# First norm, layer border and last norm taken in parts, with ScalarE sharing the scaling and copies

### Which function is being tuned?

```python
x = hidden_states                                   # (2, 512, 256) f32, H = 256
x = x + layernorm(attn(layernorm(x)))               # gated delta rule, 16 key heads, 32 value heads
x = x + layernorm(ffn(layernorm(x)))
def layernorm(x, eps=1e-5):                         # over the last axis, no weight
    return (x - mean(x)) / sqrt(var(x) + eps)
def attn(x):
    qkvz = x @ W_qkvz; ba = x @ W_ba                # W_ba gives beta and the decay g of each value head
    ...                                             # conv of 4 taps, silu, chunked delta rule
    return rmsnorm(core * silu(z)) @ W_out
def ffn(x):
    probs = softmax(x @ router_w); w, idx = top_k(probs, 2); w = w / sum(w)
    y_e = (silu(x @ w_gate[e]) * (x @ w_up[e])) @ w_down[e]      # e = 0..7, hidden width 128
    shared = (silu(x @ sw_gate) * (x @ sw_up)) @ sw_down         # hidden width 256
    return sum_e combine[:, e] * y_e + shared
```

### What was edited?

The first norm runs by halves: statistics, root and scaling of units 0 to 3, then of 4 to 7, and GpSimd's other constants move behind the two roots; ScalarE makes the two first-half copies of `xnT`. At the border, VectorE norms chunks 0 to 2 (six units) before it takes the last chunk's sum, then chunk 3 (two units). It sums X + acc * rstd only and leaves the shift (-mean * rstd) out, since the second norm does not see it; ScalarE adds the shift to X after the second feed-forward tile. ScalarE scales for the second norm unit by unit, TensorE transposes each unit as it comes, and ScalarE makes six of the eight copies. `acc` is no longer cleared: the first weighing writes it. The two halves of the shared tile add up in PSUM and VectorE adds them once without a weight. The last norm goes by four pairs of units, VectorE doing statistics, ScalarE scaling, and each pair has a sum and a store of its own.

```diff
-PRO_NORM, PRO_ABS, PRO_G, PRO_DVE = 2, 12, 14, 19
-PRO_POOL, PRO_ACT = 3 + 3 + 5 + E + 7 + 1, 5
+PRO_NORM, PRO_ABS, PRO_G, PRO_DVE = 3, 12, 14, 19
+PRO_EARLY = 3 + 2
+PRO_POOL, PRO_ACT = PRO_EARLY + 4 + 6 + E + 7 + 1, 7
 CONV_STEPS, BASE_STEPS, RR_STEPS, K_STEPS = 2 * 8, 2 * BLK - 4, 2, 2
 
 MASKED = -1e30
-EP_NORMS, EP_XN2, EP_EXP, EP_COMB = (2, 7, 37), 9, 15, 35
+EP_PART, EP_XN2, EP_EXP, EP_COMB, EP_LAST = 7, 16, 18, 38, 4
 
...
-            sp.wait_ge(s["layer_done"], 1)
-            sp.dma_start(of, X).then_inc(s["out_stored"], 16)
-            sp.wait_ge(s["out_stored"], 16)
-
-
-        def norm(dve, steps, src, dst, pool_wait, second_half=None):
-            for u in range(UNITS):
-                if u == CH and second_half:
-                    dve.wait_ge(second_half, 16)
-                t = dve.bn_stats(stats[:, u], src[:, u])
-            steps.did(t)
+            for g in range(4):
+                sp.wait_ge(s["layer_done"], g + 1)
+                sp.dma_start(of[:, 2 * g:2 * g + 2], X[:, 2 * g:2 * g + 2]).then_inc(s["out_stored"], 16)
+            sp.wait_ge(s["out_stored"], 64)
+
+
+        def rstd_of(po, steps, dst, var, half):
+            steps.did(po.tensor_scalar(dst, var, 1.0, LN_EPS, ALU.mult, ALU.add))
             steps.wait()
-            for u in range(UNITS):
-                t = dve.bn_aggr(moments[:, u], stats[:, u])
-            k = steps.did(t)
-            pool_wait()
-            for u in range(UNITS):
-                t = dve.tensor_scalar(dst[:, u], src[:, u], moments[:, u, 0:1], rstd[:, u:u + 1],
-                                      ALU.subtract, ALU.mult)
-                if u % CH == CH - 1:
-                    steps.did(t)
-            return k
-
-        def rstd_of(po, steps):
-            steps.did(po.tensor_scalar(rstd[:], moments[:, :, 1], 1.0, LN_EPS, ALU.mult, ALU.add))
-            steps.wait()
-            steps.did(po.tensor_tensor(rstd[:], rstd[:], minus_half[:, 0:UNITS], ALU.pow))
+            steps.did(po.tensor_tensor(dst, dst, half, ALU.pow))
...
+            assert st_.k == PRO_EARLY, st_.k
+            for hf in range(2):
+                po.wait_ge(s["pro_dve"], PRO_NORM * hf + 2)
+                rstd_of(po, st_, rstd[:, hf * CH:(hf + 1) * CH], moments[:, hf * CH:(hf + 1) * CH, 1],
+                        minus_half[:, 0:CH])
...
             ep = Steps(po, s["ep_pool"])
-            for done in EP_NORMS:
-                po.wait_ge(s["ep_dve"], done)
-                rstd_of(po, ep)
-
+
+            def first_norm(part, lo, hi):
+
+                def of(t):
+                    return t.rearrange("p (b c) -> p b c", b=B)[:, :, lo:hi]
+
+                for k, mo, rs in ((2, moments, rstd), (6, moments2, rstd2)):
+                    po.wait_ge(s["ep_dve"], part * EP_PART + k)
+                    rstd_of(po, ep, of(rs[:]), of(mo[:, :, 1]), of(minus_half[:, 0:UNITS]))
+
+            first_norm(0, 0, CH - 1)
+            first_norm(1, CH - 1, CH)
+            for g in range(4):
+                po.wait_ge(s["ep_dve"], EP_COMB + EP_LAST * g + 3)
+                rstd_of(po, ep, rstd[:, 2 * g:2 * g + 2], moments[:, 2 * g:2 * g + 2, 1], minus_half[:, 0:2])
...
-            pe.wait_ge(s["pro_pool"], PRO_POOL)
+            pe.wait_ge(s["pro_pool"], PRO_EARLY)
             for hf in range(2):
-                pe.wait_ge(s["pro_dve"], PRO_NORM + 1 + hf)
+                pe.wait_ge(s["pro_dve"], PRO_NORM * (1 + hf))
...
-            pe.wait_ge(s["pro_dve"], PRO_NORM + 6)
+            pe.wait_ge(s["pro_act"], 3)
             wba = U2[:, 0, :].rearrange("p (k c) -> p k c", k=KT)
             for u in range(UNITS):
+                if u == CH:
+                    pe.wait_ge(s["pro_dve"], 2 * PRO_NORM + 2)
...
-                pe.wait_ge(s["ep_dve"], EP_XN2 - 1 + hf)
-                for k in range(KT):
-                    for i in range(4):
-                        mm = pe.transpose(bank[2 * k + hf][:, i * P:(i + 1) * P], lin_x()[:, hf * 4 + i, k * P:(k + 1) * P],
-                                          ident[:])
-                    mm.then_inc(s["ep_pe"], 1)
-            pe.wait_ge(s["ep_dve"], EP_XN2 + 4)
+            ready = 0
+            for part in (range(0, CH - 1), range(CH - 1, CH)):
+                for c in part:
+                    for u in (c, CH + c):
+                        ready += 1
+                        pe.wait_ge(s["x2_normed"], ready)
+                        for k in range(KT):
+                            mm = pe.transpose(bank[2 * k + u // CH][:, c * P:(c + 1) * P], lin_x()[:, u, k * P:(k + 1) * P],
+                                              ident[:])
+                mm.then_inc(s["ep_pe"], 1)
+            pe.wait_ge(s["ep_act"], 6)
+            pe.wait_ge(s["ep_dve"], EP_XN2)
...
-            down(FT - 2, 0)
-            down(FT - 1, 1)
+            for g in range(4):
+                pe.wait_ge(s["f_h"], (FT - 1) * 2 + g // 2 + 3)
+                pe.wait_ge(s["f_y"], (FT - 2) * 4 + g + 1)
+                for x_ in range(2):
+                    u = 2 * g + x_
+                    for i in range(2):
+                        mm = pe.matmul(bank[4 + g][:, x_ * H:(x_ + 1) * H], hT[i][:, u * P:(u + 1) * P],
+                                       w_down_of[i], start=(i == 0), stop=(i == 1))
+                mm.then_inc(s["f_down"], 1)
...
+            for k in range(KT):
+                a.wait_ge(s["pro_filled"], k + 1)
+                pa.did(a.activation(xnT[:, k, 0:S], bank[2 * k][:], ACT.Copy))
...
+            def second_norm(part, lo, hi):
+
+                a.wait_ge(s["ep_dve"], EP_PART * (part + 1))
+                for c in range(lo, hi):
+                    for u in (c, CH + c):
+                        a.activation(lin_x()[:, u], X[:, u], ACT.Identity, scale=rstd2[:, u:u + 1],
+                                     bias=shift2[:, u:u + 1]).then_inc(s["x2_normed"], 1)
+
+            second_norm(0, 0, CH - 1)
+            a.wait_ge(s["ep_pe"], 1)
+            for k in range(KT):
+                for hf in range(2):
+                    ea.did(a.activation(xnT[:, k, hf * S:hf * S + (CH - 1) * P], bank[2 * k + hf][:, 0:(CH - 1) * P],
+                                        ACT.Copy))
+            second_norm(1, CH - 1, CH)
+            a.wait_ge(s["ep_pe"], 2)
+            for hf in range(2):
+                ea.did(a.activation(xnT[:, 0, hf * S + (CH - 1) * P:(hf + 1) * S], bank[hf][:, (CH - 1) * P:S], ACT.Copy))
             a.wait_ge(s["ep_dve"], EP_EXP)
             ea.did(a.activation(probs, logits, ACT.Exp))
             for e in range(FT):
@@ -1080,6 +1118,14 @@
 
                     a.wait_ge(s["f_gu"], e * 2 + b + 1)
                     a.activation(thf[:, b], bank[2 * b][:], ACT.Silu).then_inc(s["f_silu"], 1)
+                if e == 1:
+                    for u in range(UNITS):
+                        a.activation(X[:, u], X[:, u], ACT.Identity, bias=shift1[:, u:u + 1]).then_inc(s["x2_shifted"], 1)
+            for g in range(4):
+                a.wait_ge(s["ep_dve"], EP_COMB + EP_LAST * (g + 1))
+                for u in (2 * g, 2 * g + 1):
+                    a.activation(acc[:, u], acc[:, u], ACT.Identity, scale=rstd[:, u:u + 1], bias=shift2[:, u:u + 1]
+                                 ).then_inc(s["x3_normed"], 1)
...
-            def pool_first():
-                d.wait_ge(s["pro_pool"], PRO_POOL + 2)
-            d.wait_ge(s["x_half_loaded"], 16)
-            norm(d, pr, x_first, flat8, pool_first, s["x_loaded"])
-            for q in range(4):
-                d.wait_ge(s["pro_filled"], q + 1)
-                k, hf = q % 2, q // 2
-                pr.did(d.tensor_copy(xnT[:, k, hf * 512:(hf + 1) * 512], bank[2 * k + hf][:]))
+            for hf in range(2):
+                d.wait_ge(s["x_loaded" if hf else "x_half_loaded"], 16)
+                at = slice(hf * CH, (hf + 1) * CH)
+                for u in range(hf * CH, (hf + 1) * CH):
+                    t = d.bn_stats(stats[:, u], x_first[:, u])
+                pr.did(t)
+                pr.wait()
+                for u in range(hf * CH, (hf + 1) * CH):
+                    t = d.bn_aggr(moments[:, u], stats[:, u])
+                pr.did(t)
+                pr.wait()
+                d.wait_ge(s["pro_pool"], PRO_EARLY + 2 * hf + 2)
+                for u in range(hf * CH, (hf + 1) * CH):
+                    t = d.tensor_scalar(flat8[:, u], x_first[:, u], moments[:, u, 0:1], rstd[:, u:u + 1],
+                                        ALU.subtract, ALU.mult)
+                pr.did(t)
+            for k in range(KT):
+                d.wait_ge(s["pro_filled"], 3 + k)
+                pr.did(d.tensor_copy(xnT[:, k, S:2 * S], bank[2 * k + 1][:]))
...
+            def first_norm(n, lo, hi):
+
+                def part(t):
+                    return t.rearrange("p (b c) -> p b c", b=B)[:, :, lo:hi]
+
+                units = [b * CH + c for c in range(lo, hi) for b in range(B)]
+                for c in range(lo, hi):
```

(134 more changed lines are left out.)

### What does the profiler show before the change?

How to read it: one execution, slowest core, us unless ns; L and a number is a source line. 1 busy time by engine, 2 the same in 40 slices (tenths; PEclk the granted TensorE clock), 3 DMA queues, 4 the chain that set the end, 5 groups by cost and what they waited for, 6 DMA issues and landing times.

```text
span 1303.3 us, 26213 instructions
## 1 busy us (share of the span) xinstructions
PE 1181.9 (91%) x9720; PEld 901.1 (69%) x9720; DVE 991.5 (76%) x2385; ACT 707.9 (54%) x1632; POOL 388.0 (30%) x424
## 2 busy tenths in 40 slices
PE   6759999999999999999999999999999997939994
PEld 4438686777777777777677868686868686825553
DVE  4868888888888979797978787979787875464446
ACT  1655757575666667566666666666566653411110
POOL 2412333333333242424233333233333222320000
PEclk9879999999999999999999999999999998878998
DMA  1330211212020303030303030303030103100100
GB/s 56 93 73 18 43 48 27 64 17 70 18 73 17 73 17 73 16 74 18 74 13 79 9 82 9 82 9 83 9 81 10 33 10 84 31 1 13 37 25 33
DMA packets 173293, 55.30 MB, mean 42 GB/s; under 512 B 108304, under 2 KB 173072, under 8 KB 173168
## 3 DMA queue, kind: packets, MB, share of 16 engines
q1 hardware_dynamic: 173168, 53.62, 17.6%
HBM read 46.11 MB, written 7.47 MB: 41 GB/s over the span
## 4 chain that ended last, share of the span: by engine, by line
PE 54%; DVE 30%; ACT 11%; issue 2%; POOL 1%; SPq 1%; DMA 0%; POOLq 0%; DVEq 0%; ACTq 0%
DVE yv L1161 10%; PE bank L620 9%; PE bank L609 6%; PE bank L838 5%; PE bank L667 5%; PE bank L653 5%; DVE prod L1216 5%; PE bank L683 4%; PE bank L697 3%; PE bank L706 3%; PE bank L592 3%; DVE ublk L1219 3%; ACT v L916 3%; PE bank L595 3%; ACT yqk L890 2%; PE bank L731 2%
## 5 line engine op out<-in xcount | busy, mean ns | idle before, releaser
L468 POOL TENSOR_TENSOR Xm<-Xm,gz 128x512 f32<-128x512 f32 x64 | 82.8, 1294 | 295.1 <-DVE Xm L1296 194.8
L1161 DVE SCALAR_TENSOR_TENSOR yv<-bank,convT,yv 128x511 f32<-128x511 f32 (+2 forms) x192 | 140.2, 744 | 32.7 <-ACT yv L884 28.1
L436 POOL TENSOR_TENSOR dec<-dec,below 128x1024 f32<-128x1024 f32 x32 | 75.0, 2363 | 282.4 <-DMA dec<-decay_rows 282.4
L1161 DVE SCALAR_TENSOR_TENSOR yqk<-bank,convT,yqk 128x511 f32<-128x511 f32 (+2 forms) x192 | 141.8, 747 | 6.5 <-ACT yqk L884 2.0
L731 PE MATMUL bank<-Wo,xT 128*128 128x256 f32 x512 | 123.6, 384 | 23.3 <-ACT xT L980 12.9
L609 PE MATMUL bank<-xnT,Wqk 128*128 128x512 f32 x256 | 124.1, 611 | 8.7 <-DVE yv L1161 8.7
L609 PE MATMUL bank<-xnT,Wv 128*128 128x512 f32 x256 | 124.2, 620 | 2.4 <-DVE attn L1197 2.4
L731 PEld LDWEIGHTS bank<-Wo,xT 128*128 128x128 f32 x512 | 92.3, 190 | 48.2 <-DVE acc L1329 22.2
L620 PE MATMUL bank<-Wz,xnT 128*128 128x256 f32 x512 | 121.3, 380 | 0.0
L620 PEld LDWEIGHTS bank<-Wz,xnT 128*128 128x128 f32 x512 | 95.2, 191 | 11.6
L1269 DVE SCALAR_TENSOR_TENSOR w_<-bank,scal,v 128x128 f32<-128x128 f32 x192 | 54.1, 345 | 64.5 <-PE bank L667 64.5
(11 more groups left out here) (178 smaller groups left out, 2464.2 us busy)
## 6 DMA issues: line engine op xcount, KB each, us to landing
dec<-decay_rows SPq DMA_DIRECT2D x32, 512.0 KB, 6.3
Wqk<-L_attn_W_qkvz_dram SPq DMA_DIRECT2D x16, 256.0 KB, 7.5
Wv<-L_attn_W_qkvz_dram SPq DMA_DIRECT2D x16, 256.0 KB, 2.8
Wz<-L_attn_W_qkvz_dram SPq DMA_DIRECT2D x16, 256.0 KB, 3.1
Wo<-L_attn_W_out_dram SPq DMA_DIRECT2D x16, 256.0 KB, 3.3
raw_blocks<-nmat SPq DMA_DIRECT2D x128, 16.0 KB, 1.7
nblk<-raw_blocks SPq DMA_DIRECT2D x16, 128.0 KB, 2.0
inv_blocks<-tblk SPq DMA_DIRECT2D x16, 128.0 KB, 1.7
```

Of the source, the lines that this page charges most:

```text
L436: po.tensor_tensor(rows, rows, below[:].unsqueeze(1).to_broadcast([P, M // 2, P]), ALU.add).then_inc(s["masked"], 1)
L468: po.tensor_tensor(by_chunk(core, c), by_chunk(core, c), by_chunk(gz, c), ALU.mult).then_inc(s["x_gated"], 1)
L1161: t = d.scalar_tensor_tensor(y_[:, back:], ring_a[j % 4][:, 0:S - back], tap_of(TAPS - 1 - back, h, j), y_[:, back:], ALU.mult, ALU.add)
```

### How long did it take before?

| | us |
|---|---|
| median of 3 runs | 1306.37 (1302.29 to 1308.71) |
| profiled execution, its own time | 1305.05 |
| span of the profile | 1303.3 |
| TensorE busy in the span | 1181.9 (91%) |
| VectorE busy | 991.5 (76%) |
| first norm: rows land, 8 transposes of the first half begin | 4.58, 12.44 |
| border: last `acc` sum ends, transposes begin, gate-up begins | 1152.2, 1171.98, 1181.0 |
| end: last norm's statistics begin, store issued | 1288.05, 1298.51 |

### Did it help?

The edit saved 0.7% of the run time.

The changed kernel took 1296.72 us (median of 5, 1292.97 to 1298.05) against 1302.83 us for the kernel before (median of 5, 1301.91 to 1308.71). The ratio is 0.993, with a 95% interval of 0.991 to 0.995, so it is faster by some 9 us, between 6.5 and 12. (The medians lie 6.1 us apart, the means of the five runs, 1304.42 and 1295.78, 8.6.) The profiled execution took 1298.05 us with a span of 1296.3, against 1305.05 with a span of 1303.3.

The account below looks back on a forecast made before the run. TensorE was taken to bound the loop and feed-forward tiles, with the change acting where it waits or has ended. Border 8.2, tail 4.3 and first norm 0.8 sum to 13.3 us, so 1293 us, range 1288 to 1299.

Parts of the forecast that it names:

- 8.2 at the border: Layer border: the router's earlier start removes 8.9 us, less 0.7 for TensorE's low clock under gate-up, net 8.2.
- 4.3 at the end: Kernel's tail: last norm by four pairs, store issued near 1296.0, a quarter of the bytes landing in about 3.0; removes 4.3 us.
- 0.8 in the first norm: First norm by halves: gate matmuls start at about 16.1 us in place of 16.9, a gain of 0.8 us.
- The border's chain: Layer border: six units' norms end near 1159, chunk 3's near 1165.4, router starts near 1167.5 in place of 1176.4; removes 8.9 us.
- The clock's term: Border into gate-up: piecemeal transposes may leave TensorE's clock at half for longer under gate-up, costing 0.7 us.
- strongest counter-case: Sixteen heads: the prologue's new timing costs 0.8 us in each, giving 1306 us; no separate chance, slower overall 0.01.

### Why was the prediction right, and where its steps were off?

The forecast was 1293 us, 13.3 us faster, from three sums: 8.2 at the border, 4.3 at the end, 0.8 in the first norm. The measured time, 1296.72 us, lies in the range of 1288 to 1299, and the direction is right; the ratio of 0.993 (0.991 to 0.995) is worth about 9 us, some two thirds of the gain that was forecast. That the time lands in the range owes something to the base: the forecast started from 1306.37 us, and the kernel before took 1302.83 when it was timed beside the changed one; from there the same 13.3 us would give 1289.5, and a range moved as far would end at 1295.5, below the measured time. With the sixteen heads set aside the two traces give 9.8 us: 5.9 at the border, 3.8 at the end, nothing in the first norm.

**The main cause of the gain** is the layer border: from the third output sum of the last head to the end of the first 32 gate-up matmuls the kernel took 50.35 us before and 44.41 changed (44.28 to 44.35 in three more kernels with the same border). Two things made it shorter. VectorE starts the norms of six units while the last output matmuls are still to come, and the chain itself has less to do (no clearing of `acc`, one sum with the scale in it, ScalarE for the scaling and for copies). With the norms back in one part, after the last chunk's sum, and all else changed, the router started 6.8 us later, the same stretch took 48.76 us, and the kernel 1300.28 us. Since 1.7 of these were output matmuls that happened to run at half clock, the earlier start is worth 5.1 of the 8.3 us by which the router came forward, but only 2.7 of the 5.9 left after gate-up; the shorter chain is worth the rest, about 3.2. Which piece of the chain brought how much was not run.

**The border's chain was sized well.** The prediction let six units' norms begin at the third sum and the last two units' follow, and had the router start 19.9 us after the third sum's end; measured 20.4. GpSimd's power took 1.32 us for six columns and 0.70 for two, where 1.3 and 0.7 were read off the rows for four and eight. ScalarE's scaling was a little longer than counted, 0.51 us a unit.

**The clock's term was the step that failed most.** The prediction took it that the clock had stayed at half from the wait until gate-up in the kernel before, and that transposes coming piecemeal would leave it low for longer; it put this at 0.7 us, all of it under gate-up. It cost 2.4: the router ran wholly at half clock and took 6.97 us where it had taken 4.81, and gate-up's first 32 matmuls 16.35 against 16.11. Before, after 3.6 us of unbroken transposes, the clock had risen to 1.00 when the router began (from about 1175.4 us), and it fell back 2.4 us into it. This high stretch, which the reading of the trace missed, is what the change lost. In the changed kernel TensorE worked in two short spells (3.15 us of transposes, a pause of 3.1, 1.18 of transposes) and the clock was still at 0.50 when the router began at 1170.80; it rose at about 1182.7, in gate-up. The router's length follows the granted clock in all seven traces in which it runs without extra matmuls (length times clock 3.5 to 3.6 us). The Trainium skill, page TensorE: Matmul & The Clock Gate, in its Part 1, says that activity releases the throttle and that idle waits bring it back. The trace of the changed kernel agrees as to the wait: the output matmuls ended at 1154.3 us and the clock was at 0.50 from about 1158.8. It differs as to activity: the router's 6.97 us of unbroken matmuls did not raise the clock. Filling the waits with unused matmuls won only 1.0 us at the border, since the clock then fell 1.1 us into the router; with a wide matmul ahead of each of the router's units as well it stayed at 1.00 there, and gate-up's first 32 matmuls took 13.84 us, but the border 45.67, as the extra matmuls cost more than they gave back. Why the clock falls in the router stays open: its narrow matmuls are the likely cause, as it fell within the router in all three traces in which the router began at 1.00. But in the one profile with the wide matmuls in it a half-clock stretch of 3.4 us had come shortly before, so they may not be what kept the clock up.

**The end of the kernel was nearly right, in part by luck: two misses in its terms partly offset each other.** The last norm by four pairs, each with a store of its own, was to win 4.3 us; measured 3.84 (22.10 to 18.26 us after the last product, VectorE's multiplication of silu by up). Putting the old end back made it 22.1 again. Of the gain, 2.3 us are the store: from the last sum to the end 2.53 us with a quarter of the bytes in the last store, 4.84 with one store put back. Only 1.5 are the shorter work: 15.7 us from the last product to the last sum, in place of 17.3. Each pair waits on its own root at GpSimd (about 1.17 us in which VectorE is idle, four times), so four pairs in series hide little. How the 1.5 divide between the pairs and the weighing that is saved (the shared tile's halves now add up in PSUM) was not run. The prediction counted 14.8 for this stretch and 3.0 for the store, where 15.7 and 2.5 were measured; it left out the 0.5 us that VectorE waits for the first pair's down results, and a pair takes 3.0 us where it had 2.9. The Trainium skill, page DMA: Bandwidth & Descriptors, section Anatomy of one DMA — SWDGE (gpsimd) path, fits about 2.0 us plus the bytes over 436 GB/s to DMAs issued by GpSimd. Carried over to these stores, which SyncE issues, that gives an estimate of 4.4 us for 1 MB and 2.6 for 256 KB; the traces have 4.8 and 2.5 from the last sum to the end, near it.

**The first norm's 0.8 us did not come.** Norming x by halves was to let the matmuls for the gates begin at 16.1 us in place of 16.9. The gate matmuls started at 16.84 us, with the old first norm at 16.88 and 16.87. In halves, VectorE scales the first half before it takes the second half's statistics, which begin at 9.51 us in place of 6.17 though the rows lie ready, and each half pays its own round trip to GpSimd (1.6 and 1.5 us). The first half's transposes begin at 9.74 us in place of 12.44, but the second half's at 14.26, no sooner than before (halfway through 12.44 to 16.09), and the gate matmuls stand behind both in TensorE's order.

**The prediction's strongest counter-case**, that the new timing of the first norm costs 0.8 us in each of the sixteen heads, did not show. In the two profiles the last head's third sum did come 2.8 us later in the changed kernel, but this goes with nine heads against six that held a 3.4 us stretch at half clock. With the old first norm put back the last head's third sum began at 1145.81 us, and in other kernels with the new one at 1143.57 to 1151.95, so two profiles of this kernel do not resolve a few us in the heads.

### What carries over to other kernels?

At a border between layers, start the norm on the rows that are there and leave only the last chunk's to the end. Here a statistics chain with a round trip to another engine per part paid where a part's chain ran in time that was idle (5.1 us at the router's start), and not in the first norm, where it did not (0.0). Cut the last store into parts, since only the last part's landing counts. When TensorE's waits get shorter and more broken, read the granted clock of the first stretch after them before you book the gain, and compare two profiles stage by stage, so that chance in a long loop is not taken for an effect.

### What did the runs show of the hardware?

- In a program that is the same from head to head, stretches of 3.4 us at half clock come in some heads, nearly always one to a head, in up to five heads in a row; such a head takes 67.5 to 68.2 us, the others 65.9 to 66.5. Between four and nine heads had one in eight profiles, and the start of the last head's third sum in those profiles (1143.57 to 1151.95 us) goes with their number and with the longer low stretch of the last head (13.6 to 23.9 us). The Trainium skill, page TensorE: Matmul & The Clock Gate, Part 1, calls the number of matmuls at the low clock at a kernel's start "run-variable"; in these profiles the low stretches vary from run to run in the middle of the kernel too.
- TensorE shown as busy all the time can still lose its clock: in the run with the waits filled, PE was busy for all of the router's 5.9 us and the clock fell from 1.00 to 0.50 after 1.1 us of it. It fell within the router, 1.1 to 2.4 us in, in all three traces in which the router began at 1.00, and not in the one with a wide matmul ahead of each of its units.
- GpSimd's power on 128 partitions took 0.70, 1.03, 1.32 and 1.65 us for 2, 4, 6 and 8 columns; a straight line through these is an estimate of some 0.4 us plus 0.16 a column.
